# The last loop of a two-layer mixture block: adapter bias by ScalarE, one tile normalised at a time, quantisation products ahead of the root mean square

## The chip, the cores and the metric

The kernel runs on one core of one Trainium2 chip. The metric is device time in microseconds (us), the median of three runs.

## The reference

x is 8 sequences of 256 tokens with 256 features. Four sub-blocks are added to x in turn: a conditioned scan attention, a mixture of eight experts (top 2) and a shared one, then the two sub-blocks that this change touches and one more. What matters here:

```python
def adapter(x, ids):                       # weights picked per sequence
    z = relu(x @ down_w[ids] + down_b[ids])            # 256 -> 128
    y = x + z @ up_w[ids] + up_b[ids]                  # 128 -> 256
    return (y - mean(y)) * rsqrt(var(y) + 1e-5) * ln_g[ids] + ln_b[ids]

def bitlinear(x, w, g):
    r = g * (x * rsqrt(mean(x * x) + 1e-6))
    scale = 127 / clip(max(abs(r)), 1e-5)
    return (round(r * scale) / scale) @ ternary(w).T

q, k, v = (bitlinear(a, w, g) for w, g in ((wq, gq), (wk, gk), (wv, gv)))   # a: the adapter's output
att = softmax(causal(q @ k.T / 4))         # 16 heads of 16
x = x + bitlinear(att @ v, wo, go)
x = x + float8_linear(category_linear(x))
```

## The kernel before, in words

2048 tokens are four tiles of 512 (T), and a tile is two sequences; tokens lie on 128 partitions as NS = 4 rows of D = 256 features where the layout is by rows, features on partitions (DC = 2 chunks) where it is transposed. Tiles go in pairs. The two tiles of a pair are two `streams`, 0 and 1. Stream 0 has its buffers in `arena`, `small_a` and PSUM banks 0 to 3, stream 1 in the space of `expert_w` (named so in the trace), `small_b` and banks 4 to 7.

The program is written per engine: each engine has its own list of instructions, and semaphores tie them together. The order on an engine is thus the order of the text. First come the condition, the scan attention and the prompt pooling (two pairs), then the experts, and last a loop over the two pairs (`Fori(0, PAIRS)` on TensorE, ScalarE and VectorE) that calls `picked`, `adapter`, `attention` and `last_ffn`. Most steps of VectorE (`dve`) and ScalarE (`act`) go through a helper `step`, which counts a semaphore and, unless told otherwise, waits for the instruction that it just issued.

In the loop:

- `picked(t)` (VectorE, L1503 to L1520) weights the two expert rows that GpSimd gathered for each token and sums them. TensorE turns the sum (L2021), and VectorE adds it to x from the scratch memory: `x2_whole`.
- `adapter(t)` on TensorE (L2015) does, for stream 0 and then for stream 1: the turn, the narrow product `down_w` (`add_up`, L1740), the upper bias by a product of ones with one row (L2031), x turned back by a product with the identity (L2035), and the up product (L2039), which all add up in two banks. ScalarE forms the relu (L904) and the root of the variance (L908). VectorE forms the statistics of both streams (`row_stats`, L1146 to L1151) and then normalises each (L1528 to L1537).
- `attention(t)` forms the integers of q, k and v (g = 0, 1, 2). ScalarE first gives the root mean square (`mean_square`, L913 and L914). `to_integers` on VectorE then is: product with g (L1546), maximum of absolute values (L1549), four small steps (L1553 to L1562), multiplication by the scale (L1565), rounding (L1014). For q and k a diagonal of scales follows (L1577). TensorE turns the integers (L2046), spreads the diagonal by a product with ones (L2062) and multiplies by the ternary weights (L1740), ScalarE copies the turned integers (L924) and the spread scale (L929), and VectorE takes the product up with the scale (q: L1595, k: L1603, v: L1610). Attention proper follows, with TensorE, VectorE and ScalarE in turns over 12 steps a stream, and `to_integers` once more (g = 3) for the output product.
- SyncE loads each pair's adapter weights (L634) when the pair before has its `adapt_ready`.

`to_integers` works both streams in step, each instruction for stream 0 and then for stream 1:

```python
for u, s in enumerate(streams):
    dve.wait_ge(*done[u])
    done[u] = step(t, v.tensor_tensor(s.scaled_in, s.scaled_in,
                                     s.sm(212, NS)[:, :, None].broadcast_to([P, NS, D]), ALU.mult), wait=False)
```

## Time and profile before

| | |
|---|---|
| median of 3 runs | 1346.42 us (1345.52 to 1346.81) |
| the profiled execution, its own time | 1344.91 us |
| its span in the profile | 1343.0 us |
| TensorE (PE) busy | 1031.3 us, 77% |
| VectorE (DVE) busy | 797.3 us, 59% |
| ScalarE (ACT) busy | 473.4 us, 35% |
| mean granted TensorE clock | 0.861 of full |
| the last loop | from about 885 us to the end, two passes |

Shares over the whole span mix stages with different limits. What the change is worth is read in the last loop. A busy TensorE is a modelled one, since its matmuls are pipelined.

### The profile page before, as it was taken

The page shows a single profiled execution, that of the slowest core. Times are in us where ns is not written, and L with a number is a line of the kernel's source. Part 1 is how long each engine was busy: PE and PEld are TensorE (multiplying, and loading weights), DVE is VectorE, ACT ScalarE, POOL GpSimd, SP SyncE. Part 2 cuts the span into 40 slices and gives each one's busy share as a digit, 9 for nine tenths or more (in the row PEclk, how much of TensorE's full clock was granted, in tenths as well). Part 3 has the DMA queues.
Part 4 walks back from the last instruction along what each step waited for, and adds up shares of the span by engine and source line. Part 5 has one row for each costly group of instructions (what it writes and reads, how often), then busy time and mean ns, then how long its engine had stood idle before and what let it go on. Part 6 is the DMA issues. An engine that isn't in the chain of part 4 may idle for free.

```text
span 1343.0 us, 16428 instructions
## 1 busy us (share of the span) xinstructions
PE 1031.3 (77%) x5274; PEld 614.1 (46%) x5287; DVE 797.3 (59%) x1502; ACT 473.4 (35%) x804; POOL 68.9 (5%) x77
## 2 busy tenths in 40 slices
PE   3996775699967856997999999972599656259945
PEld 1682322366822323643666666541267434136633
DVE  4765996645459975332322332237967573887866
ACT  1314773322147833201222222202257711216751
POOL 0000000000000000071000000152000000000000
PEclk9997887789977877998999999976789976578977
DMA  6000000151320002072111111264000001000000
GB/s 239 1 1 1 0 1 0 63 180 40 142 94 0 1 1 79 16 296 84 43 47 47 43 45 45 88 186 124 3 1 2 1 23 43 0 1 2 2 1 32
DMA packets 37418, 67.68 MB, mean 50 GB/s; under 512 B 7481, under 2 KB 28002, under 8 KB 35810
## 3 DMA queue, kind: packets, MB, share of 16 engines
q1 hardware_dynamic: 27794, 45.27, 10.2%
q0 software_dynamic: 3792, 16.26, 3.2%
q10 hardware_dynamic: 5760, 5.25, 1.2%
q8 instruction: 39, 0.64, 0.2%
q14 instruction: 33, 0.27, 0.1%
HBM read 44.73 MB, written 22.02 MB: 50 GB/s over the span
## 4 chain that ended last, share of the span: by engine, by line
PE 58%; DVE 25%; issue 10%; ACT 5%; SPq 1%; DVEq 0%; DMA 0%; ACTq 0%
PE psum L1740 37%; PE psum L1793 4%; PE psum L2090 3%; PE psum L2102 3%; DVE expert_w L1210 2%; DVE arena L1210 2%; PE psum L1970 2%; PE psum L2120 1%; PE psum L1993 1%; SPq L537 1%; PE psum L2083 1%; ACT expert_w L943 1%; DVE arena L1296 1%; DVE expert_w L1296 1%; PE psum L1978 1%
## 5 line engine op out<-in xcount | busy, mean ns | idle before, releaser
L1740 PE MATMUL psum<-expert_w,arena 128*128 x640 | 221.7, 489 | 4.0 <-DVE arena L1500 2.3
L1740 PEld LDWEIGHTS psum<-expert_w,arena 128*128 128x128 f32 x640 | 116.0, 191 | 53.3 <-issue 45.2
L1491 DVE SCALAR_TENSOR_TENSOR arena<-arena,psum 128x512 f32<-128x512 f32 x40 | 27.5, 687 | 132.3 <-ACT arena L885 132.3
L2046 PE MATMUL psum<-ident_b,arena 128*128 128x128 bf16 x64 | 8.2, 308 | 99.2 <-DVE arena L1014 76.4
L1740 PE MATMUL psum<-arena,w_in 128*128 128x512 f32 (+1 forms) x72 | 51.7, 865 | 12.5 <-DVE arena L1284 12.5
L895 ACT ACTIVATE arena<-psum 128x256 f32<-128x256 f32 x40 | 15.3, 383 | 121.7 <-PE psum L1740 121.7
L2046 PEld LDWEIGHTS psum<-ident_b,arena 128*128 128x128 bf16 x64 | 6.2, 139 | 102.3 <-DVE arena L1014 77.7
L1740 PE MATMUL psum<-arena,expert_w 128*128 128x512 f32 (+1 forms) x112 | 44.5, 560 | 7.0 <-DVE arena L1678 3.9
L885 ACT ACTIVATE arena<-psum 128x512 f32<-128x512 f32 x40 | 23.9, 597 | 70.2 <-PE psum L1740 70.2
L1210 DVE SCALAR_TENSOR_TENSOR arena<-zpad_a,vecs,arena 128x512 f32<-128x512 f32 (+1 forms) x54 | 37.1, 738 | 18.4 <-ACT zpad_a L796 18.4
L1495 DVE SCALAR_TENSOR_TENSOR arena<-arena,psum 128x512 f32<-128x512 f32 x40 | 27.5, 687 | 33.3 <-PE psum L1740 33.3
L1740 PE MATMUL psum<-expert_w 128*128 128x256 f32 (+1 forms) x144 | 39.8, 428 | 4.1 <-DVE expert_w L1520 2.7
L1210 DVE SCALAR_TENSOR_TENSOR expert_w<-zpad_b,vecs,expert_w 128x512 f32<-128x512 f32 (+1 forms) x54 | 36.8, 739 | 9.3 <-ACT zpad_b L796 9.3
L1618 DVE TENSOR_REDUCE small_a<-psum 128x4 f32<-128x1024 f32 (+1 forms) x24 | 29.4, 1224 | 18.8 <-PE psum L2090 17.9
L1618 DVE TENSOR_REDUCE small_b<-psum 128x4 f32<-128x1024 f32 (+1 forms) x24 | 29.4, 1224 | 17.4 <-PE psum L2090 16.5
L1740 PEld LDWEIGHTS psum<-arena,w_in 128*128 128x128 f32 (+1 forms) x72 | 16.4, 246 | 44.8 <-issue 27.1
L1740 PEld LDWEIGHTS psum<-arena,expert_w 128*128 128x128 f32 x112 | 24.3, 221 | 26.0 <-issue 23.6
L1740 PE MATMUL psum<-expert_w,w_in 128*128 128x512 f32 (+1 forms) x72 | 36.1, 633 | 0.0
L1740 PEld LDWEIGHTS psum<-expert_w 128*128 128x128 f32 x144 | 27.0, 190 | 14.5 <-issue 8.4
L1470 DVE SCALAR_TENSOR_TENSOR arena<-arena,psum 128x512 f32<-128x512 f32 x16 | 11.0, 687 | 37.5 <-ACT arena L879 37.5
L943 ACT ACTIVATE arena<-psum,small_a 128x256 f32<-128x256 f32 x64 | 30.3, 474 | 4.7 <-ACT arena L951 2.3
L943 ACT ACTIVATE expert_w<-psum,small_b 128x256 f32<-128x256 f32 x64 | 30.3, 474 | 4.2 <-ACT expert_w L951 2.7
(551 smaller groups left out, 2212.1 us busy)
## 6 DMA issues: line engine op xcount, KB each, us to landing
expert_w<-in_expert_w POOLq DMA_DIRECT2D x5, 1536.0 KB, 13.3
expert_w<-in_expert_w SPq DMA_DIRECT2D x4, 1536.0 KB, 13.5
slot_in_scratch<-expert_w SPq DMA_DIRECT2D x1, 5120.0 KB, 19.1
arena<-slot_in_scratch SPq DMA_DIRECT2D x40, 128.0 KB, 2.0
slot_out_scratch<-arena ACTq DMA_DIRECT2D x40, 128.0 KB, 1.7
expert_w<-x_scratch SPq DMA_DIRECT2D x4, 512.0 KB, 5.4
expert_w<-in_cat_w SPq DMA_DIRECT2D x8, 256.0 KB, 3.7
x_scratch<-arena SPq DMA_DIRECT2D x3, 512.0 KB, 5.4
```

Of the source, the lines that this page charges most:

```text
L885: a(slot_h[q], psum[:, q, :], ACT.Tanh, scale=0.5).then_inc(slot_tanh.sem, 1)
L943: step(t, a(s.probs[bank][:, cols], s.bank(bank)[:, cols], ACT.Exp, bias=s.sm(320 + g.at + bank * g.per + j, 1)), probs_ready if end else ...
L1210: return step(t, v.scalar_tensor_tensor(acc, s.zpad[0:p, which, :, j:j + S], col("conv_k", TAPS * chunk + j, p), acc, ALU.mult, ALU.add), ...
L1296: step(t, v.tensor_tensor_scan(total[:, tokens], one.broadcast_to([P, S]), part[:, tokens], 0.0, ALU.mult, ALU.add), sums_ready if end els ...
L1491: v.scalar_tensor_tensor(slot_h[q], slot_h[q], 1.0, psum[:, q, :], ALU.add, ALU.mult) \
L1495: v.scalar_tensor_tensor(slot_g[q], slot_h[q], 0.5, psum[:, 2 + q, :], ALU.mult, ALU.mult) \
L1618: step(t, v.tensor_reduce(out=s.sm(320 + g.at, 2 * g.per), in_=s.bank(0, 2).rearrange("p a (j k) -> p (a j) k", j=g.per), axis=AX.X, op=AL ...
L1740: ins = mm(dst, lhs, rhs, start=k == 0, stop=k == len(pairs) - 1)
L1793: ins = mm(s.bank(c)[:, k * P:(k + 1) * P], s.scaled[d % 2][:, k, c * P:(c + 1) * P], powers[:, d, :], start=d == 0 and k == 0, stop=d == ...
L1970: ins = mm(psum[:, bank, :], down_weight(m, c), g_buf[:, m, :], start=m == 0, stop=m == FC - 1, skip_group_check=True)
L2090: ins = mm(s.bank(bank)[:, j * g.width:(j + 1) * g.width], s.q_t[lanes, four, g.s * P:(g.s + 1) * P], s.k_t[lanes, four, g.b * S:g.b * S + ...
L2102: ins = nc.tensor.transpose(streams[bank].bank(2)[:, k * P:(k + 1) * P], s.probs[bank][:, k * P:(k + 1) * P], w["ident"][:, :])
```

## The change

It touches the last loop only. The upper bias of the adapter no longer goes through TensorE: ScalarE adds it to x by features into a new buffer `xb`, and TensorE sums `xb` instead of x. TensorE's adapter is cut into three functions and its order over the streams is written out. VectorE finishes one stream's normalisation before it begins the next one's statistics, and applies gain and bias to four rows at once. `to_integers` is cut into `products`, `root_means` and `scales`, with the products ahead of the wait for the root mean square. For k and v ScalarE multiplies by the scale and adds the rounding constant (`scaled`), and VectorE subtracts the constant (`rounded`).

```diff
+                self.quant = [self.scaled_in, rows(17), self.scaled_in, self.scaled_in]
+                self.xb = chunks(11, 2)
...
-                    own(s.adapt_bu[:, b, :], "up_b", who, "a b d -> (a b) d", own_in[u])
+                    own(s.adapt_bu[:, b, :], "up_b", who, "a p c -> (a p) c", own_in[u])
...
             def adapter(t):
                 for u, s in enumerate(streams):
+                    act.wait_ge(x2_whole.sem, x2_whole.at(t, 1, u))
+                    act.wait_ge(own_in[u].sem, own_in[u].at(t, 6 * BT * 16))
+                    for b in range(BT):
+                        for c in range(DC):
+                            step(t, a(s.xb[:, c, b * S:(b + 1) * S], s.x[:, c, b * S:(b + 1) * S], ACT.Identity,
+                                      bias=s.adapt_bu[:, b, c:c + 1]), xb_ready if (b, c) == (BT - 1, DC - 1) else None)
                     act.wait_ge(pe_bottle.sem, pe_bottle.at(t, 1, u))
...
+                def scaled(g):
+                    at = (212, 220)[g - 1]
+                    for u, s in enumerate(streams):
+                        act.wait_ge(quant_asked.sem, quant_asked.at(t, g, u))
+                        for k in range(NS):
+                            row = s.quant[g][:, k, :]
+                            step(t, a(row, row, ACT.Identity, bias=col("magic"), scale=s.sm(at + k, 1)),
+                                 quant_scaled if k == NS - 1 else None)
+
                 for g in range(3):
...
+                    if g == 0:
+                        scaled(1)
+                        scaled(2)
...
-                    mean_square(t, s, s.head_out, s.scaled_in, rms_in)
+                    mean_square(t, s, s.head_out, s.rows(13), rms_in)
...
                     row_stats(t, s, s.token_banks(1), adapt_stats)
-                for u, s in enumerate(streams):
                     dve.wait_ge(adapt_std.sem, adapt_std.at(t, 1, u))
...
                     for k, op in ((0, ALU.mult), (1, ALU.add)):
-                        for b in range(BT):
-                            mine = s.attn_in[:, 2 * b:2 * b + 2, :]
-                            row = s.adapt_rows[:, k, b, :][:, None, :].broadcast_to([P, 2, D])
-                            step(t, v.tensor_tensor(mine, mine, row, op), adapt_ready if (b, k) == (1, 1) else None)
...
+                        row = s.adapt_rows[:, k, :, :][:, :, None, :].broadcast_to([P, BT, 2, D])
+                        step(t, v.tensor_tensor(mine, mine, row, op), adapt_ready if k else None)
...
+            def to_integers(t, g, rows, dst, at):
+                done = products(t, g, rows, 212)
+                root_means(t, 1 if g == 0 else 2)
+                scales(t, at, 212, done)
...
+            def rounded(t, g):
+                for u, s in enumerate(streams):
+                    dve.wait_ge(quant_scaled.sem, quant_scaled.at(t, g, u))
+                    dve.wait_ge(pe_int_t.sem, pe_int_t.at(t, g, u))
+                    step(t, v.tensor_scalar(s.int_rows, s.quant[g], MAGIC, None, ALU.subtract), int_ready)
...
             def attention(t):
                 dve.wait_ge(g_rows_in.sem, 16)
...
+                to_integers(t, 0, lambda s: s.attn_in, lambda s: s.int_rows, 224)
+                for u, s in enumerate(streams):
+                    step(t, v.tensor_scalar(s.sm(216, NS), s.sm(224, NS), qk_scale[:, 0:1], None, ALU.mult))
+                    diagonals(t, s, 216, diag_ready)
+                for u in (0, 1):
+
+                    dve.wait_ge(out_stored[u].sem, out_stored[u].at(t, 0))
+                scales(t, 228, 212, products(t, 1, lambda s: s.attn_in, 212), quant_asked)
+                scales(t, 232, 220, products(t, 2, lambda s: s.attn_in, 220), quant_asked)
+                rounded(t, 1)
...
+                rounded(t, 2)
...
-                    for b in range(BT):
-                        mm(s.bank(1 + b).rearrange("p (k d) -> p k d", k=2), w["ones"][0:1, 0:1].broadcast_to([1, P]),
-                           s.adapt_bu[:, b, :][:, None, :].broadcast_to([1, 2, D]), start=True, stop=False, skip_group_check=True)
...
+                picked_turned(0, streams[0])
+                narrow(0, streams[0])
+                picked_turned(1, streams[1])
+                wide(0, streams[0])
+                narrow(1, streams[1])
+                wide(1, streams[1])
```

The small steps of `scales` and the products are those of before, in the same order; what is left out of the diff is that cut, the three new semaphore names and the new column `magic` among the vectors.

How it moves instructions, at two places. On TensorE in the adapter, before (L2021 turns the gathered rows, L1740 is the narrow product, L2031 the bias, L2035 the sum with x, L2039 the up product; w_in holds stream 1's gathered rows):

```order
L2021 MATMUL psum<-ident,expert_w 128x128 x8
L2025 ISA
L1740 MATMUL psum<-arena,expert_w 128x256 x4
L2031 MATMUL psum<-expert_w,ones 128x512 x2
L2035 MATMUL psum<-ident,arena 128x128 x8
L2037 REGISTER_ALU
L2039 MATMUL psum<-expert_w,arena 128x256 x4
L2018 REGISTER_ALU
L2021 MATMUL psum<-ident,w_in 128x128 x8
L1740 MATMUL psum<-expert_w 128x256 x4
```

and with the change (L2054 turns, L1774 is the narrow product, L2070 the sum, L2074 the up product):

```order
L2054 MATMUL psum<-ident,expert_w 128x128 x8
L2060 ISA
L1774 MATMUL psum<-arena,expert_w 128x256 x4
L2051 REGISTER_ALU
L2054 MATMUL psum<-ident,w_in 128x128 x8
L2067 REGISTER_ALU
L2070 MATMUL psum<-ident,arena 128x128 x8
L2072 REGISTER_ALU
L2074 MATMUL psum<-expert_w,arena 128x256 x4
L1774 MATMUL psum<-expert_w 128x256 x4
```

The turn of stream 1 stands ahead of stream 0's sum and up product, and the bias products are gone.

On VectorE, from the last small steps of k to k's integers and q's result, before (L1565 multiplies by the scale, L1014 rounds, L1577 is k's diagonal, L1595 takes q up):

```order
L1562 TENSOR_TENSOR small_b<-small_b 128x4
L1564 REGISTER_ALU
L1565 TENSOR_TENSOR arena<-arena,small_a 128x1024
L1564 REGISTER_ALU
L1565 TENSOR_TENSOR expert_w<-expert_w,small_b 128x1024
L1568 REGISTER_ALU
L1014 TENSOR_SCALAR arena<-arena 128x1024
L1131 REGISTER_ALU
L1568 REGISTER_ALU
L1014 TENSOR_SCALAR expert_w<-expert_w 128x1024
L1131 REGISTER_ALU
L1577 TENSOR_SCALAR arena<-ident,small_a 128x128 x4
```

and with the change (L1570 is the product with g, L1573 the maximum, both now of v; they follow k's last small step L1589, and v's small steps and then k's rounding L1608 stand behind them):

```order
L1589 TENSOR_TENSOR small_b<-small_b 128x4
L1570 TENSOR_TENSOR arena<-arena,expert_w 128x1024
L1570 TENSOR_TENSOR expert_w<-expert_w 128x1024
L1572 REGISTER_ALU
L1573 TENSOR_REDUCE small_a<-arena 128x4
L1572 REGISTER_ALU
L1573 TENSOR_REDUCE small_b<-expert_w 128x4
L1579 REGISTER_ALU
L1580 TENSOR_TENSOR small_a<-small_a 128x4
L1579 REGISTER_ALU
L1580 TENSOR_TENSOR small_b<-small_b 128x4
L1582 REGISTER_ALU
```

The two multiplications by the scale have left VectorE, and v's products, maxima and small steps have come between k's small steps and k's rounding.

## Rows read from the trace of the kernel before

**Rows 1.** The page, chain that ended last: shares of the span by engine.

```profile
PE 58%; DVE 25%; issue 10%; ACT 5%; SPq 1%; DVEq 0%; DMA 0%; ACTq 0%
```

**Rows 2.** Timeline, adapter of stream 0: start us, us, engine, line, operation [idle before].

```profile
888.24 1.97 PE L2021 MATMUL psum<-ident,expert_w 128*128 128x128 f32 x8 [5.40 <-DVE expert_w L1516]
...
891.77 3.78 PE L1740 MATMUL psum<-arena,expert_w 128*128 128x256 f32 x8 [1.56 <-DVE arena L1520]
...
895.48 3.78 PE L2031 MATMUL psum<-expert_w,ones 1*128 1x512 f32 x4
895.59 0.98 ACT L904 ACTIVATE arena<-psum,expert_w 128x256 f32<-128x256 f32 x2 [17.47 <-PE psum L1740]
...
899.19 3.78 PE L2035 MATMUL psum<-ident,arena 128*128 128x128 f32 x16
...
902.76 2.61 PE L2039 MATMUL psum<-expert_w,arena 128*128 128x256 f32 x8
...
906.35 1.22 DVE L1520 TENSOR_TENSOR expert_w<-expert_w,psum 128x1024 f32<-128x1024 f32 x1 [11.73 <-issue]
...
1135.43 1.22 DVE L1520 TENSOR_TENSOR expert_w<-expert_w,psum 128x1024 f32<-128x1024 f32 x1 [11.35 <-issue]
```

**Rows 3.** Timeline, statistics and normalisation.

```profile
907.62 1.99 PE L1740 MATMUL psum<-expert_w 128*128 128x256 f32 x8 [1.37 <-DVE expert_w L1520]
...
909.25 0.28 DVE L1151 BATCH_NORM_AGGREGATE small_a<-small_a 128x2 f32<-128x6 f32 x3
...
910.65 1.28 ACT L908 ACT_TABLE_LOAD   x1
...
922.29 0.18 DVE L1528 RECIPROCAL small_b<-small_b 128x4 f32<-128x4 f32 x1
...
924.44 2.87 DVE L1537 TENSOR_TENSOR expert_w<-expert_w 128x512 f32<-128x512 f32 x4
```

**Rows 4.** Timeline, from the root mean square to the first small step of q.

```profile
929.89 0.18 DVE L1584 RECIPROCAL small_b<-small_b 128x4 f32<-128x4 f32 x1 [2.28 <-ACT small_b L914]
930.11 1.22 DVE L1546 TENSOR_TENSOR arena<-arena,expert_w 128x1024 f32<-128x1024 f32 x1
...
934.64 0.15 DVE L1553 TENSOR_TENSOR small_a<-small_a 128x4 f32<-128x4 f32 x1
```

**Rows 5.** Timeline, k and v.

```profile
941.67 1.23 DVE L1546 TENSOR_TENSOR arena<-arena,expert_w 128x1024 f32<-128x1024 f32 x1
...
947.07 1.22 DVE L1565 TENSOR_TENSOR arena<-arena,small_a 128x1024 f32<-128x1024 f32 x1
...
949.35 0.68 DVE L1014 TENSOR_SCALAR arena<-arena 128x1024 bf16<-128x1024 f32 x1
...
955.35 1.02 ACT L924 ACTIVATE arena<-psum 128x1024 bf16<-128x1024 bf16 x1 [9.42 <-PE psum L2046]
...
960.46 1.89 PE L1740 MATMUL psum<-arena,tern_qk 128*128 128x512 bf16 x8 [0.80 <-ACT arena L929]
...
967.69 2.29 DVE L1603 TENSOR_TENSOR arena<-psum,arena 128x2048 f32<-128x2048 f32 x1
...
970.13 1.01 PE L2046 MATMUL psum<-ident_b,arena 128*128 128x128 bf16 x8 [6.05 <-DVE arena L1603]
```

**Rows 6.** Timeline, heads to the small steps of the output's integers.

```profile
1063.93 0.42 DVE L1646 TENSOR_TENSOR expert_w<-psum,small_b 128x256 f32<-128x256 f32 x1
...
1069.87 0.18 DVE L1667 RECIPROCAL small_b<-small_b 128x4 f32<-128x4 f32 x1 [2.31 <-ACT small_b L914]
...
1074.62 0.15 DVE L1553 TENSOR_TENSOR small_a<-small_a 128x4 f32<-128x4 f32 x1
```

**Rows 7.** Busy time by stretches of 5 us: us, PE, PEld, DVE, ACT, POOL busy, granted clock, DMA.

```profile
900.00:905.00 5.00, 5.00 (x21) 4.63 (x21) 0.00 (x0) 0.00 (x0) 1.01 (x1) 0.58 0.20 56
985.00:990.00 5.00, 5.00 (x31) 3.71 (x28) 3.14 (x3) 1.65 (x2) 0.00 (x0) 0.50 0.00 0
1035.00:1040.00 5.00, 5.00 (x53) 3.42 (x50) 3.73 (x5) 3.75 (x8) 0.00 (x0) 1.00 0.02 5
```

More of the change, by code:

```diff
@@ L246, in __init__ @@
                 self.cat_w = part(2048, 1024, "p (b c n) -> p b c n", b=BT, c=DC)
[L247 removed]
+                self.adapt_bu = own[:, 3072:3072 + BT * DC].rearrange("p (b c) -> p b c", b=BT)
                 self.adapt_bd = own[:, 3584:3584 + BT]
@@ L1532, in adapter, with root_means, products @@
                     dve.wait_ge(own_in[u].sem, own_in[u].at(t, 6 * BT * 16))
+                    mine = s.attn_in.rearrange("p (b k) d -> p b k d", b=BT)
                     for k, op in ((0, ALU.mult), (1, ALU.add)):
-                        for b in range(BT):
-                            mine = s.attn_in[:, 2 * b:2 * b + 2, :]
-                            row = s.adapt_rows[:, k, b, :][:, None, :].broadcast_to([P, 2, D])
-                            step(t, v.tensor_tensor(mine, mine, row, op), adapt_ready if (b, k) == (1, 1) else None)
-            def to_integers(t, g, rows, dst, at):
+                        row = s.adapt_rows[:, k, :, :][:, :, None, :].broadcast_to([P, BT, 2, D])
+                        step(t, v.tensor_tensor(mine, mine, row, op), adapt_ready if k else None)
+            def root_means(t, k):
+                for u, s in enumerate(streams):
+                    dve.wait_ge(rms_in.sem, rms_in.at(t, k, u))
+                    step(t, v.reciprocal(s.sm(208, NS), s.sm(204, NS)))
+            def products(t, g, rows, inv):
                 row = g_rows[:, g, :][:, None, :].broadcast_to([P, NS, D])
@@ L1545, in to_integers, with scales @@
                 for u, s in enumerate(streams):
[L1546 removed]
+                    done[u] = step(t, v.tensor_tensor(s.quant[g], rows(s), row, ALU.mult), wait=False)
                 for u, s in enumerate(streams):
                     dve.wait_ge(*done[u])
[L1549 removed]
+                    done[u] = step(t, v.tensor_reduce(out=s.sm(inv, NS), in_=s.quant[g], axis=AX.X, op=ALU.max,
                                                      apply_absolute_value=True), wait=False)
+                return done
+            def scales(t, at, inv, done, asked=None):
                 for u, s in enumerate(streams):
                     dve.wait_ge(*done[u])
[L1553 removed]
+                    done[u] = step(t, v.tensor_tensor(s.sm(inv, NS), s.sm(inv, NS), s.sm(208, NS), ALU.mult), wait=False)
                 for u, s in enumerate(streams):
                     dve.wait_ge(*done[u])
[L1556 removed]
+                    done[u] = step(t, v.tensor_scalar(s.sm(at, NS), s.sm(inv, NS), 1e-5, 1.0 / 127, ALU.max, ALU.mult), wait=False)
                 for u, s in enumerate(streams):
                     dve.wait_ge(*done[u])
[L1559 removed]
+                    done[u] = step(t, v.reciprocal(s.sm(inv, NS), s.sm(at, NS)), wait=False)
                 for u, s in enumerate(streams):
                     dve.wait_ge(*done[u])
[L1562 removed]
+                    done[u] = step(t, v.tensor_tensor(s.sm(inv, NS), s.sm(inv, NS), s.sm(208, NS), ALU.mult), asked, wait=False)
+                return done
+            def to_integers(t, g, rows, dst, at):
+                done = products(t, g, rows, 212)
+                root_means(t, 1 if g == 0 else 2)
+                scales(t, at, 212, done)
                 for u, s in enumerate(streams):
@@ new lines, in attention @@
+                    step(t, v.tensor_scalar(s.sm(216, NS), s.sm(224, NS), qk_scale[:, 0:1], None, ALU.mult))
[5 more added lines that the diff above has]
+                rounded(t, 1)
+                for u, s in enumerate(streams):
+                    dve.wait_ge(pe_scale.sem, pe_scale.at(t, 1, u))
+                    diagonals(t, s, 228, diag_ready)
+                    dve.wait_ge(pe_q.sem, pe_q.at(t, 1, u))
+                    dve.wait_ge(scale_ready.sem, scale_ready.at(t, 1, u))
+                    step(t, v.tensor_tensor(s.q_t, s.bank(0, 4), s.qk_scale_b[:, None, :].broadcast_to([P, 4, T]),
+                                            ALU.mult), q_ready)
@@ L1599, in attention @@
+                rounded(t, 2)
+                for u, s in enumerate(streams):
+                    step(t, v.tensor_scalar(s.sm(232, NS), s.sm(232, NS), w_scale[:, 2:3], None, ALU.mult))
                 for u, s in enumerate(streams):
                     dve.wait_ge(pe_k.sem, pe_k.at(t, 1, u))
-                    dve.wait_ge(out_stored[u].sem, out_stored[u].at(t, 0))
                     step(t, v.tensor_tensor(s.k_t, s.bank(0, 4), s.qk_scale_b[:, None, :].broadcast_to([P, 4, T]), ALU.mult),
@@ L1663, in attention @@
                     quotients(NM - 1, u, s)
-                for u, s in enumerate(streams):
-                    dve.wait_ge(rms_in.sem, rms_in.at(t, 2, u))
-                    step(t, v.reciprocal(s.sm(208, NS), s.sm(204, NS)))
                 to_integers(t, 3, lambda s: s.head_out, lambda s: s.y_rows, 236)
@@ L2015, in adapter, with picked_turned @@
             def adapter(t):
-                for u, s in enumerate(streams):
+                def picked_turned(u, s):
                     pe.wait_ge(picked_sum.sem, picked_sum.at(t, 1, u))
@@ L2023, in adapter, with narrow @@
                     ins.then_inc(pe_picked_t.sem, 1)
+                def narrow(u, s):
                     pe.wait_ge(x2_whole.sem, x2_whole.at(t, 1, u))
@@ L2271, in setup_arrays @@
     put("fbias", chunk_cols(f["L1_ffn_bias"], DC))
-    for name, value in (("eps5", 1e-5), ("eps6", 1e-6), ("half_pi", np.pi / 2), ("zero", 0.0)):
+    for name, value in (("eps5", 1e-5), ("eps6", 1e-6), ("half_pi", np.pi / 2), ("zero", 0.0), ("magic", MAGIC)):
         put(name, np.full((P, 1), value, np.float32))
```

40 lines of the change are left out of this document (10 added, 30 removed).

## The prediction

> **What bounds the kernel now.** I read the chain of waits first: 58% of it is TensorE and 25% VectorE, so stages differ and each must be read by itself [rows 1]. The change touches only the last loop, which runs twice from about 885 us on, so I then read the timeline of its first pass, stage by stage, and last the granted clock by stretches. Both tiles of a pair are worked by the same engines, stream 0 under the name arena and stream 1 under expert_w.
>
> In the adapter TensorE does everything of stream 0 before it turns the gathered rows of stream 1 [rows 2]: narrow products from 891.77, the bias product with ones (L2031), the sum with x (L2035), the up products (L2039). So VectorE stands idle for 11.73 us before it can add stream 1's rows at 906.35, and does so again (11.35) in the second pass. The releaser is shown as "issue", but its turn by TensorE had just ended (L2039 ended at 905.37, the next turn is 1 us long), so TensorE is what it waited for. TensorE runs at the lower of its two clocks (1.2 GHz) up to about 904: the same eight matmuls take 3.78 us at 891.77 and 1.99 at 907.62 [rows 2, 3]. After that VectorE carries the chain: statistics of both streams, both normalisations, then the integers of q, k and v. TensorE and ScalarE wait for it. In k, the first product of TensorE ends at 962.35 but VectorE takes it up at 967.69, being busy with v [rows 5]. Before the integers of q and of the output, VectorE idles while ScalarE forms the root mean square (2.28 us shown ahead of 929.89, 2.31 ahead of 1069.87) [rows 4, 6].
>
> **The change, part by part.** All is per pair; both passes have the same order, and I take the first for both.
>
> *Adapter.* Removed on TensorE: 4 one-row bias matmuls a pair, 3.78 us for stream 0 at the lower clock [rows 2]. Moved: stream 1's turn (8 transposes, 1.97 us at the lower clock) goes ahead of stream 0's sum and up products. Added on ScalarE: 8 additions of the bias on 128x256. No row shows one. The nearest are its two 128x256 with a bias, 0.98 us for both, so 0.49 each [rows 2]; below it I take 0.42, and above it 0.75 as an allowance for a second pointer operand and for the wait after each. I take 0.5. The walk, in times of the trace: narrow(0) 891.77 to 895.55, turn(1) to 897.5, VectorE adds x(1) until 898.8 (1.22), ScalarE has x(0) with its bias by 893.8 and x(1) by 900.9, both in time. Sum(0) takes 3.78, until 901.3; the clock is at 0.58 over 900 to 905 [rows 7], which puts its rise at about 904.2, so up(0) ends at 904.7. Then at the full clock narrow(1) 1.99 to 906.7, sum(1) and up(1) 1.9 each to 910.5. Statistics of stream 0, some 1.9 us (before, from x's end at 907.57 to 909.53) [rows 3], end at 906.7. A new wait comes here: VectorE now wants stream 0's standard deviation at once, and ScalarE has first stream 1's two relus (0.98, to 907.7), then a table load of 1.28 and the root, to 909.3. So 2.6 us are lost where none were. One tile's normalisation was 5.02 us (922.29 to 924.44 + 2.87); its four 128x512 products and sums (2.87) become two of 128x1024 (1.22 each), so 4.6. Stream 0 is ready at 914.0, stream 1's statistics at 915.9, its root at 916.3, and stream 1 at 920.9 against 927.31: **6.4 us** gained. Were the clock to stay low throughout, narrow(1) would end 2.2 us later and the gain be 4.0.
>
> *Products ahead of the root mean square.* Before, 7.33 us pass from stream 1 ready (927.31) to the first small step of q (934.64): ScalarE's squares, then two products and two maxima, 4.53 from 930.11 [rows 4]. After, the products start at once: 4.53 + 0.1, and the two reciprocals behind them some 0.4; the squares and root (done 2.6 us after 927.31, when the reciprocal of 929.89 started) fit under them. 5.0 in place of 7.3: **2.3 us**. At the end the same: stream 1's heads are ready at 1064.35, the last root came just before 1069.87 and the first small step at 1074.62, with products and maxima (4.53) between. They now lie beside ScalarE's squares, so the small steps begin at about 1070.1, behind the last reciprocal: **4.5 us** [rows 6].
>
> *k and v.* Removed on VectorE: four multiplications of 128x1024, a pitch of 1.14 each (2.28 from 947.07 to 949.35). Added on ScalarE: 16 of 128x256, 0.5 each, 8 us in two batches. But the order changes too: v's products and scales (5.40, as k's from 941.67 to 947.07) now come ahead of k's rounding. So k's rounding starts at 941.67 + 2 x 5.40 = 952.5, not 949.35, and q's result and k's transposes come 3.1 us **later**. k's first product ends at 962.35 + 3.1 = 965.4. VectorE has only roundings left, is free by 962.6, and takes k up at 965.5 instead of 967.69: **2.2 us**. Of 4.56 us taken off VectorE half is given back, since TensorE's k product is late next. ScalarE's first batch must end by 952.5 (5.4 us for 8: up to 0.67 each), its second, from 952.5, by the copy of k's transposes at 955.35 + 3.1 = 958.4 (0.74 each). At 0.5 neither binds [rows 5].
>
> Here a rule speaks against the change. The row: VectorE multiplies a whole tile of 128x1024 in 1.22 us, ScalarE would need four times 0.5. The Trainium skill (ScalarE: Activation LUTs, Rules for kernel authors) says to give additions and multiplications to VectorE. Per instruction the trace agrees, but the multiplication is on VectorE's chain and ScalarE waits there. The page's price, an estimate from its fixed and per-element figures, is 0.49 us with one pointer operand and 0.59 with two, by which the sum stays what it is.
>
> *At nothing.* The upper bias is loaded with two columns per partition instead of a row (8 loads in all); it is issued long before its use, and if it came late each pass would lose that. The root's scratch moves to other rows: no time. The wait for stored results moves from k's result to before k's products, some 30 us ahead, and 20 us after the stores were issued. The last integers' rounding is unchanged, as is all of attention between.
>
> The sum is 6.4 + 2.3 + 2.2 + 4.5 = 15.4 us a pair, 30.8 for two. The profiled execution took 1344.91 us (span 1343.0), so 1314.1; the median of the runs is 1.5 above it, so I forecast **1315.6**.
>
> **The rivals.**
> 1. *The clock gains as well.* Today 7.8 us lie between the end of k's first product (962.35) and v's first transposes (970.13) [rows 5], and attention opens at 0.50 (985 to 990) [rows 7]. With k 3.1 later and v 2.2 earlier that becomes 2.5, so the upper clock could last through v (1 us a pair) and the opening of attention (5 us at 0.50 cost some 2.5, up to 4 in a pair). Against: inside attention's opening are idle gaps of its own. Gain up to 4 a pair: 1308. The Trainium skill (TensorE: Matmul & The Clock Gate, Part 1) has an idle array fall back to the lower clock; the rows here agree in that, and by the page the shorter gap favours this rival.
> 2. *ScalarE or the clock is late.* If a scaling costs 0.9, the second batch starts at 954.3 and ends at 961.5, so the copy of k's transposes is 3 us late, and 6 in two pairs: 1322. If TensorE stays low in the adapter, 2.4 a pair: 1320.
> 3. *The change does not do what it says:* stream 1's sum waits for its own x from memory, not for TensorE. Speaks for it that the profile names no releaser for that wait; against, that the sum came 0.1 us behind the turn's end in both passes. Only the first pass could lose, at most the 6.4: 1322.
> 4. *Slower.* The changed stages move where attention meets TensorE's clock. If attention ran at the lower clock, each us of it in which TensorE is busy would cost about half. The gain of 30.8 is gone at 62 us more at 0.50, of the 2 x 94 us from v's transposes (970.13) to the last heads (1064.35) [rows 5, 6]; at 80 us more the time would be 1315.6 + 40 = 1356. Against: TensorE is busy 5.00 of 5 at 1.00 from 1035 to 1040 [rows 7], with no row of that stretch changed.
>
> **How the numbers follow.** Forecast 0.60 (1312 to 1319), clock gains 0.15, late ScalarE or clock 0.17, change without its effect 0.04, slower 0.03, and 0.01 for no difference. The range, 1305 to 1324, takes in the forecast and most of the first two rivals. Below 0.2% (2.7 us) a measurement of this kernel can't tell a change from none. Faster 0.96, same 0.01, slower 0.03.
>
> **What would show it.** Right: VectorE's 11.7 us gap ahead of the sum of stream 1 is about 2; a gap of some 2.7 us ahead of the first normalisation, ended by ScalarE; no gap before the small steps of q; k's rounding 11 us after its products began, k's result waiting for TensorE; at the end a gap below 1 us where 2.3 stood twice. Wrong: ScalarE's 128x256 scaling above 0.67 us with VectorE waiting on it, the clock at 0.50 inside attention, or the two new 128x1024 forms far above 1.22.

## The result, and the profile after

The change took 1303.38 us in the median of 4 runs (1297.83 to 1304.19), the kernel before, beside it, 1346.07 (1345.52 to 1346.81). The ratio is 0.9674, with an interval of 0.9646 to 0.9701. 42.7 us are gained where 30.8 were forecast, and the time is 1.6 us below the range. The profiled execution's span is 1301.2 us (before 1343.0).

From both timelines each pass can be cut at the same events. An event is the start of the named instruction of VectorE; times are in us, first pass / second pass.

| stretch | before | change | gain | forecast a pair |
|---|---|---|---|---|
| start of the kernel to x of stream 0 | 890.41 | 889.74 | 0.7 | 0 |
| x of stream 0 to the first small step of q | 44.23 / 43.85 | 32.29 / 31.37 | 11.9 / 12.5 | 8.7 |
| to attention's first maximum | 44.17 / 44.18 | 41.29 / 41.04 | 2.9 / 3.1 | 2.2 |
| to the last heads of stream 1 | 85.12 / 83.53 | 82.02 / 85.12 | 3.1 / -1.6 | 0 |
| to the first small step of the output | 10.69 / 10.68 | 6.25 / 6.25 | 4.4 / 4.4 | 4.5 |
| the rest of the pass | 45.26 / 40.88 | 44.85 / 40.98 | 0.4 / -0.1 | 0 |
| sum | | | 41.8 | 30.8 |

"The rest of the pass" runs to the next pass's x of stream 0, in the second pass to the end of the span.

The chain of waits has shifted little: TensorE and VectorE have larger shares of a shorter span, "issue" a smaller one.

```profile
PE 59%; DVE 27%; issue 7%; ACT 5%; SPq 1%; DVEq 0%; DMA 0%; ACTq 0%
```

The second row of the table holds most of it. The timeline of the change there, as in [rows 2, 3] (start and duration in us, engine, line; in brackets the idle time before it and what ended it):

```profile
889.74 1.22 DVE L1543 TENSOR_TENSOR arena<-expert_w,psum 128x1024 f32<-128x1024 f32 x1 [2.22 <-PE psum L2054]
891.10 3.78 PE L1774 MATMUL psum<-arena,expert_w 128*128 128x256 f32 x8 [1.56 <-DVE arena L1543]
892.36 2.13 ACT L911 ACTIVATE arena<-arena,expert_w 128x256 f32<-128x256 f32 x4
894.67 1.92 PE L2054 MATMUL psum<-ident,w_in 128*128 128x128 f32 x8
896.38 2.13 PE L2070 MATMUL psum<-ident,arena 128*128 128x128 f32 x16
896.68 1.22 DVE L1543 TENSOR_TENSOR expert_w<-expert_w,psum 128x1024 f32<-128x1024 f32 x1 [2.74 <-issue]
898.35 1.89 PE L2074 MATMUL psum<-expert_w,arena 128*128 128x256 f32 x8
902.00 0.98 ACT L915 ACTIVATE expert_w<-psum,expert_w 128x256 f32<-128x256 f32 x2 [1.93 <-PE psum L1774]
903.00 1.28 ACT L919 ACT_TABLE_LOAD   x1
904.30 0.30 ACT L919 ACTIVATE small_a<-small_a,vecs 128x4 f32<-128x4 f32 x1
904.70 0.18 DVE L1550 RECIPROCAL small_a<-small_a 128x4 f32<-128x4 f32 x1 [2.58 <-ACT small_a L919]
914.03 2.48 DVE L1558 TENSOR_TENSOR expert_w<-expert_w 128x1024 f32<-128x1024 f32 x2
921.37 0.18 DVE L1563 RECIPROCAL small_b<-small_b 128x4 f32<-128x4 f32 x1
922.03 0.16 DVE L1580 TENSOR_TENSOR small_a<-small_a 128x4 f32<-128x4 f32 x1 [0.48 <-DVE small_b L1563]
```

The gap of 11.73 us ahead of x of stream 1 has become 2.74. The new wait for ScalarE is there, 2.58 us (forecast 2.6). But the sum with x, 16 matmuls at 896.38, takes 2.13 us and not 3.78, and the up products behind it 1.89 and not 2.61 [rows 2]: TensorE is at its upper clock already. The windows of the same stretch say so (length, then busy us of PE, PEld, DVE, ACT and POOL with their instructions, the granted clock, DMA share and GB/s), first of the change:

```profile
890.00:895.00 5.00, 3.90 (x10) 3.08 (x11) 3.78 (x9) 3.40 (x6) 3.75 (x4) 0.50 0.52 177
895.00:900.00 5.00, 5.00 (x32) 4.82 (x31) 1.22 (x1) 2.83 (x6) 3.78 (x5) 0.83 0.34 96
900.00:905.00 5.00, 5.00 (x33) 4.62 (x32) 2.07 (x11) 2.60 (x5) 3.78 (x5) 1.00 0.34 105
```

then of the kernel before:

```profile
895.00:900.00 5.00, 5.00 (x10) 1.97 (x9) 0.00 (x0) 0.95 (x2) 4.04 (x4) 0.50 0.34 105
```

Both have PE busy for 5.00 of 5 us from 895 to 900, but before, TensorE ran only 10 matmuls there, most of the time the one-row product with ones, and stayed at 0.50. The two levels are 0.50 and 1.00, so 0.83 over 5 us means that some two thirds of them were at 1.00; with shorter windows the clock rises at 896.75, 5.65 us after the narrow product of stream 0 started. Before, it rose at 904.2, 12.4 us after it.

In k and v, to be read against [rows 5]:

```profile
934.61 2.50 ACT L937 ACTIVATE arena<-arena,vecs,small_a 128x256 f32<-128x256 f32 x4 [1.29 <-DVE small_a L1589]
942.58 2.50 ACT L937 ACTIVATE expert_w<-expert_w,vecs,small_b 128x256 f32<-128x256 f32 x4
952.77 2.29 DVE L1640 TENSOR_TENSOR arena<-psum,arena 128x2048 f32<-128x2048 f32 x1 [2.35 <-PE psum L1774]
955.21 0.61 PE L2088 MATMUL psum<-ident_b,arena 128*128 128x128 bf16 x8 [0.82 <-DVE arena L1640]
```

A scaling by ScalarE has a pitch (from one start to the next) of 0.625 us, below the limit of 0.67, and k's result now waits 2.35 us for TensorE, where the forecast had 2.9. At the output [rows 6] the small steps follow 6.25 us after the last heads:

```profile
1045.34 0.42 DVE L1683 TENSOR_TENSOR expert_w<-psum,small_b 128x256 f32<-128x256 f32 x1
1045.80 1.22 DVE L1570 TENSOR_TENSOR arena<-arena,expert_w 128x1024 f32<-128x1024 f32 x1
1051.29 0.18 DVE L1563 RECIPROCAL small_b<-small_b 128x4 f32<-128x4 f32 x1 [0.79 <-ACT small_b L925]
1051.59 0.17 DVE L1580 TENSOR_TENSOR small_a<-small_a 128x4 f32<-128x4 f32 x1
```

The stretch of attention, which the change doesn't touch, gained 3.1 us in the first pass and lost 1.6 in the second. The granted clock accounts for both: within it TensorE was at 0.50 for some 10 us before and 3 with the change in the first pass, 7 and 10 in the second. The same holds over all runs below, the kernel before and the change included, two passes each: 3 us at 0.50 go with 82.0 to 82.3 us of attention, 7 with 83.1 to 83.7, 10 with 85.1 to 85.2.

### The profile page after: what moved, and what is told of

It reads as the page before. It is cut to its first block, busy times and chain, and to the rows that moved or that the text cites. A ratio compares the mean times of both kernels' runs of the same rounds, so it can differ in the third digit from the quotient of the medians.

```text
span 1301.2 us, 16486 instructions
## 1 busy us (share of the span) xinstructions
PE 1010.6 (78%) x5270; PEld 605.6 (47%) x5271; DVE 787.1 (60%) x1486; ACT 500.8 (38%) x852; POOL 69.5 (5%) x77
## 4 chain that ended last, share of the span: by engine, by line
PE 59%; DVE 27%; issue 7%; ACT 5%; SPq 1%; DVEq 0%; DMA 0%; ACTq 0%
PE psum L1774 38%; PE psum L1827 4%; PE psum L2132 3%; PE psum L2144 3%; DVE expert_w L1234 3%; DVE arena L1234 3%; PE psum L2004 2%; PE psum L2162 1%; PE psum L2027 1%; SPq L542 1%; DVE arena L1320 1%; PE psum L2125 1%; DVE expert_w L1320 1%; ACT expert_w L967 1%; DVE arena L1313 1%
## 5 line engine op out<-in xcount | busy, mean ns | idle before, releaser
L1774 PE MATMUL psum<-expert_w,arena 128*128 x640 | 221.7, 490 | 3.9 <-DVE arena L1524 2.3
L1774 PEld LDWEIGHTS psum<-expert_w,arena 128*128 128x128 f32 x640 | 116.2, 192 | 53.0 <-issue 44.8
L1774 PE MATMUL psum<-arena,w_in 128*128 128x512 f32 (+1 forms) x72 | 48.8, 822 | 13.3 <-DVE arena L1308 13.3
L890 ACT ACTIVATE arena<-psum 128x512 f32<-128x512 f32 x40 | 23.9, 597 | 70.2 <-PE psum L1774 70.2
L1774 PE MATMUL psum<-arena,expert_w 128*128 128x512 f32 (+1 forms) x112 | 44.5, 561 | 7.0 <-DVE arena L1712 3.9
L1774 PE MATMUL psum<-expert_w 128*128 128x256 f32 (+1 forms) x144 | 39.6, 427 | 1.4 <-ACT expert_w L874 1.4
L1774 PE MATMUL psum<-expert_w,w_in 128*128 128x512 f32 (+1 forms) x72 | 37.2, 649 | 0.0
L1774 PEld LDWEIGHTS psum<-arena,expert_w 128*128 128x128 f32 x112 | 24.4, 221 | 25.9 <-issue 23.6
L1774 PEld LDWEIGHTS psum<-arena,w_in 128*128 128x128 f32 (+1 forms) x72 | 16.1, 243 | 42.4 <-issue 22.8
L884 ACT ACTIVATE arena<-psum 128x512 f32<-128x512 f32 x16 | 9.6, 597 | 60.7 <-PE psum L1774 60.7
L1774 PEld LDWEIGHTS psum<-expert_w 128*128 128x128 f32 x144 | 27.3, 190 | 11.3 <-issue 8.4
```

The lines of the kernel that those rows point to most:

```text
L890: a(slot_h[q], psum[:, q, :], ACT.Tanh, scale=0.5).then_inc(slot_tanh.sem, 1)
L1774: ins = mm(dst, lhs, rhs, start=k == 0, stop=k == len(pairs) - 1)
```

## The experiments

"Rise" is the time from the start of stream 0's narrow product to the rise of TensorE's clock, first / second pass; "adapter stretch" is the second row of the table above. Before: rise 12.4 / 11.7, adapter stretch 44.23 / 43.85. Change: rise 5.65 / 3.75, adapter stretch 32.29 / 31.37.

**Bias by ScalarE alone**, in the kernel before, with TensorE's old order (ScalarE's additions and `xb` come in as in the change):

```diff
...
-                    for b in range(BT):
-                        mm(s.bank(1 + b).rearrange("p (k d) -> p k d", k=2), w["ones"][0:1, 0:1].broadcast_to([1, P]),
-                           s.adapt_bu[:, b, :][:, None, :].broadcast_to([1, 2, D]), start=True, stop=False, skip_group_check=True)
+                    pe.wait_ge(xb_ready.sem, xb_ready.at(t, 1, u))
...
```

> The kernel before with one part of the change: the upper bias added to x by ScalarE, TensorE's order over the streams as before. Theory (the product of one row with ones keeps TensorE at its lower clock, so without it the clock rises 4 to 6 us after the narrow product of stream 0 starts, not 12): the sum of stream 1's x starts about 5 us earlier and the second bias product's 2 us go too, 7 us a pair, ratio about 0.989. Rival (the clock rises where it did, and the order of the streams brought it forward in the changed kernel): 1.5 us ahead of stream 1's sum and 2 us behind it, 3.5 us a pair, ratio 0.995.

Measured 1330.34 us (1329.64 to 1331.33), ratio 0.9891 [0.9874, 0.9908]. Rise 5.6 / 4.8, adapter stretch 37.18 / 36.78: shorter by 7.1 us a pair, more than the product's own time.

**The bias product kept on TensorE, but over 128 rows.** The bias is loaded to all partitions and the stationary side is the identity in place of ones, so matmuls and columns are as many as before:

```diff
-                        mm(s.bank(1 + b).rearrange("p (k d) -> p k d", k=2), w["ones"][0:1, 0:1].broadcast_to([1, P]),
-                           s.adapt_bu[:, b, :][:, None, :].broadcast_to([1, 2, D]), start=True, stop=False, skip_group_check=True)
+                        mm(s.bank(1 + b).rearrange("p (k d) -> p k d", k=2), w["ident"][:, :],
+                           s.adapt_bu[:, b, :][:, None, :].broadcast_to([P, 2, D]), start=True, stop=False, skip_group_check=True)
```

> The kernel before with its bias product on 128 rows: the bias is loaded to all partitions and the stationary operand is the identity. Number, columns and order of the matmuls stay, only the rows in use change from 1 to 128. Theory (one row keeps the clock low): the clock rises about 5 us after the narrow product's start instead of 12, the rest up to stream 1's sum runs in half the time, 3 to 4 us a pair, ratio about 0.994 to 0.995. Rival (rows don't matter, only that TensorE is busy): the clock rises at the same place as before and the ratio is 1.000.

1335.29 us (1332.83 to 1336.19), ratio 0.993 [0.9913, 0.9947]. Rise 5.7 / 5.4, adapter stretch 40.25 / 40.10. Its timeline:

```profile
891.32 3.78 PE L1740 MATMUL psum<-arena,expert_w 128*128 128x256 f32 x8 [1.56 <-DVE arena L1520]
894.89 2.93 PE L2031 MATMUL psum<-expert_w,ident 128*128 128x512 f32 x4
897.65 1.95 PE L2035 MATMUL psum<-ident,arena 128*128 128x128 f32 x16
902.30 1.22 DVE L1520 TENSOR_TENSOR expert_w<-expert_w,psum 128x1024 f32<-128x1024 f32 x1 [8.14 <-issue]
```

and its windows, to be held against the row of before above, which has 0.50 there:

```profile
895.00:900.00 5.00, 5.00 (x24) 3.38 (x23) 0.00 (x0) 0.95 (x2) 3.77 (x5) 0.80 0.33 101
900.00:905.00 5.00, 3.63 (x22) 3.04 (x21) 2.58 (x5) 0.00 (x0) 2.54 (x3) 1.00 0.26 66
```

The number of rows differs, and what comes with it: the stationary operand is the identity, which loads 128 rows, and the bias is loaded to all partitions. These were not told apart. Count, columns and order of the matmuls are the same. The clock rises 6.7 and 6.3 us earlier, and that is worth 3.9 us a pair. Leaving the product out as well (the run above) is worth another 3.2.

**TensorE's new order alone**, one-row product kept:

```diff
...
+                picked_turned(0, streams[0])
+                narrow(0, streams[0])
+                picked_turned(1, streams[1])
+                wide(0, streams[0])
+                narrow(1, streams[1])
+                wide(1, streams[1])
```

> The kernel before with TensorE's new order in the adapter (stream 1's rows turned ahead of stream 0's bias, sum and up products), the bias product of one row kept, VectorE and ScalarE as before. Theory: VectorE's gap ahead of stream 1's sum falls from 11.7 to about 3 us, but the clock still rises only some 4 to 5 us after stream 0's bias product has ended, up(1) ends about where it did, and VectorE with its old order waits for that: 0 to 1 us a pair, ratio 0.999 to 1.000. Rival (the order brings the clock forward): up(1) ends 5 us or more earlier, ratio 0.992 or less.

1337.42 us (1333.25 to 1339.68), ratio 0.9949 [0.993, 0.9968]. I missed: the adapter stretch is 40.93 / 40.29, 3.3 and 3.6 us shorter. With the order the clock rises earlier too (5.6 / 4.2); stream 1's turn, over all 128 rows, now comes between the narrow and the one-row product. In the second pass the clock fell again although TensorE was busy for 2.00 of every 2 us: 1.00 over 1120 to 1122, where the one-row product ran, 0.67 over 1122 to 1124, 0.50 over 1124 to 1126, and 0.98 again from 1126 on. How much of the 3.3 and 3.6 us is the clock and how much the order by itself, this run doesn't tell.

**The change with the one-row bias product back on TensorE**, a mirror of the first edit:

> The changed kernel with the bias back on TensorE as a product of one row. Theory: the clock rises late again (about 12 us after the narrow product's start), stream 1's normalisation ends 5 to 7 us later than in the changed kernel, in each pass: about 1314 to 1317 us, which is what the prediction's walk with a rise at 904 gave. Rival (the order did it): only the bias products' own time is lost, 1.5 to 2.5 us a pair, about 1307 us.

1309.92 us (1307.67 to 1311.09), ratio 0.9737 [0.972, 0.9754], between the two forecasts. The rise comes early (5.5 / 3.9), but in the second pass the clock falls again at about 1108.0, 0.6 us after the one-row product has ended and within the sum with x, and is back at about 1111.4:

```profile
1105.40 1.98 PE L2061 MATMUL psum<-expert_w,ones 1*128 1x512 f32 x4
1107.31 3.17 PE L2065 MATMUL psum<-ident,arena 128*128 128x128 f32 x16
...
1106.00:1108.00 2.00, 2.00 (x10) 1.00 (x9) 0.79 (x1) 0.00 (x0) 0.00 (x0) 1.00 0.00 0
1108.00:1110.00 2.00, 2.00 (x12) 2.00 (x11) 0.00 (x0) 0.00 (x0) 0.00 (x0) 0.51 0.04 8
1110.00:1112.00 2.00, 2.00 (x9) 1.73 (x8) 0.00 (x0) 0.00 (x0) 0.00 (x0) 0.64 0.00 0
1112.00:1114.00 2.00, 2.00 (x11) 1.77 (x10) 1.22 (x4) 0.00 (x0) 0.00 (x0) 1.00 0.00 0
```

TensorE is busy for all of it. This is what the order alone did in its second pass. Adapter stretch 34.27 / 35.20.

**The same with the product over 128 rows** (the edit of the second experiment in the change):

> The changed kernel with the bias on TensorE again, but on 128 rows (bias loaded to all partitions, identity as the stationary operand). If one row is what let the clock fall again in the second pass of the run that kept the one-row product, it stays at 1.00 here from its rise on in both passes, and from x to q's first small step the passes take 32.3 to 34.3 us, where one row gave 34.3 and 35.2. Rival (any further 4 us of products do the same): the clock falls in a pass here too.

1304.66 us (1303.51 to 1304.89), ratio 0.9703 [0.9669, 0.9737]. The clock rises at 5.5 / 4.0 and doesn't fall, adapter stretch 33.94 / 33.21. So in the change's order the one row costs 0.3 and 2.0 us, and having the product at all 1.7 and 1.8.

**Products and maxima ahead of the root mean square, alone**, in the kernel before:

```diff
...
+                if g in (0, 3):
+                    root_means(t, 1 if g == 0 else 2)
...
```

> The kernel before with one part of the change: products and maxima ahead of the wait for the root mean square, for q and for the output, and the root's scratch in other rows. By the prediction's walk 2.3 us a pair for q and 4.5 for the output, 13.6 us in all, ratio 0.990. Rival (ScalarE's squares and VectorE's products slow each other when they read the same rows at once): the products take over 1.22 us each and the ratio is 0.993 or more.

1325.55 us (1323.35 to 1326.63), ratio 0.9865 [0.9837, 0.9892]. 4.45 us a pair at the output, 2.2 in the first pass's adapter stretch (42.04), as expected; the products still take 1.22 us each, so the rival falls. In all it gained 18 us where 13.6 were expected. The second pass's adapter stretch is 37.88, some 4 us more gain: there the clock rose 3.8 us after the narrow product started, 0.1 us after the one-row product began, and stayed up over it. Why it rose so early, with nothing changed ahead of it in TensorE's adapter, is not shown.

```profile
1121.37 2.02 PE L2032 MATMUL psum<-expert_w,ones 1*128 1x512 f32 x4
...
1120.00:1123.00 3.00, 3.00 (x8) 1.33 (x6) 0.50 (x2) 0.95 (x2) 0.00 (x0) 0.75 0.00 0
1123.00:1126.00 3.00, 3.00 (x21) 2.60 (x21) 0.00 (x0) 0.00 (x0) 0.00 (x0) 1.00 0.03 5
```

**The change with k and v scaled by VectorE**, in the old order:

```diff
-                rounded(t, 1)
...
+                for g in range(3):
+                    to_integers(t, g, lambda s: s.attn_in, lambda s: s.int_rows, 224 + 4 * g)
...
```

> The changed kernel with k and v scaled and rounded by VectorE as before, in the order of before; adapter and root mean square as changed. If the part was worth what the prediction's walk gave it (2.2 us a pair) or what the two traces show between q's first small step and attention's first maximum (2.9 and 3.1), this stretch takes 44.2 us again and the time is 5 to 6 us above the changed kernel's, give or take the 3 us by which attention and the last product differ with the clock. Rival (the 4.6 us of multiplications taken off VectorE count in full): 9 us.

1304.21 us (1302.24 to 1305.16), ratio 0.9698 [0.9663, 0.9732]. The stretch from q's small step to attention lengthens as expected, to 44.37 / 44.10 (3.1 a pair). But the second pass's attention takes 82.02 us where it took 85.12 in the change, and the output's tail (from its small step to stream 1's last result) 33.3 where it took 36.5. The median is within 1 us of the change's, where 5 to 6 were expected, give or take 3. By the ratios, each to the kernel before beside it, the two differ by some 3 us, and their intervals overlap, so the total can't tell 0 from the expected 5.

**The change with VectorE's old order in the adapter**, statistics of both streams first:

```diff
+                for u, s in enumerate(streams):
                     dve.wait_ge(adapt_std.sem, adapt_std.at(t, 1, u))
```

> The changed kernel with VectorE's old order over the streams in the adapter: statistics of both, then both normalisations. From the changed kernel's trace: stream 0's statistics end at 902.1, stream 1's can start at 905.5, when its up product ends, and end at 907.4; both roots are long ready or ready at once, and the two normalisations take 4.6 each, until 916.6. In the changed kernel it was 916.5. So VectorE's order is worth nothing: same time within 2 us, 1302 to 1305 us, with the gap of 2.6 us (ended by ScalarE) replaced by one of 3.4 (ended by TensorE). Rival (one tile at a time is what makes the gain): over 3 us a pair slower, 1309 us or more.

1309.29 us (1307.24 to 1309.91), ratio 0.9744 [0.9717, 0.977]. The adapter stretch is 32.50 / 31.33, the change's own: the new order of VectorE is worth nothing there, as expected. Yet the run is 6 us longer where at most 2 were expected, all behind the adapter: above all the first pass's attention (85.17 / 85.18 against 82.02 / 85.12), and in the first pass the output's tail, 36.2 us where it was 34.0. As that could be chance, both were **run again on one chip**:

> The changed kernel with VectorE's old order over the streams once more, beside the changed kernel itself on one chip. The first run of it was 6 us slower than the changed kernel had been, though from x to q's first small step its passes took the same 32.5 and 31.3 us; the excess lay in attention (85.2 twice) and behind it, where no instruction differs. Theory (that excess is where TensorE's clock happens to fall, and moves from execution to execution): on one chip the two medians differ by under 3 us, and in the profile the stretches of attention take one of the values seen before (82.0, 83.5 or 85.1). Rival (VectorE's order has a lasting cost behind the adapter): 5 us or more again, with attention at 85 in both passes.

> The changed kernel itself once more. Its four first times lay from 1297.8 to 1304.2. Theory (the clock's fall differs from execution to execution): ratio 0.966 to 0.971 to the kernel before, the adapter stretch 32.3 and 31.4 us as in the first profile within 0.5, attention at one of 82.0, 83.5 or 85.1 in each pass. Rival (the first profile was typical in all stages): attention 82.0 and 85.1 again.

1307.85 us (1306.96 to 1311.42), ratio 0.9728 [0.971, 0.9746], against 1303.58 (1298.70 to 1304.02), 0.9691 [0.9676, 0.9705]. The difference stands, against my theory that it moves from execution to execution: 4.3 us in the medians, and the fastest of the one is 2.9 above the slowest of the other. (The change's profile is of its fastest execution.) In the profiles attention again takes 85.11 / 85.12 against 82.02 / 83.40, and the tail 36.25 / 36.23 against 33.34 / 33.40. The windows, of the old order first, then of the change:

```profile
930.00:935.00 5.00, 4.52 (x18) 2.06 (x18) 5.00 (x13) 2.53 (x4) 0.00 (x0) 0.59 0.01 4
...
970.00:975.00 5.00, 5.00 (x32) 3.88 (x32) 3.14 (x3) 2.04 (x3) 0.00 (x0) 0.50 0.00 0
975.00:980.00 5.00, 5.00 (x42) 3.44 (x41) 3.20 (x4) 1.82 (x3) 0.00 (x0) 0.65 0.00 0
```

```profile
930.00:935.00 5.00, 3.88 (x16) 1.64 (x17) 5.00 (x13) 3.35 (x5) 0.00 (x0) 0.99 0.00 0
...
970.00:975.00 5.00, 5.00 (x53) 3.34 (x52) 4.06 (x4) 2.15 (x3) 0.00 (x0) 0.89 0.00 0
975.00:980.00 5.00, 5.00 (x62) 3.48 (x64) 4.06 (x5) 3.89 (x7) 0.00 (x0) 1.00 0.02 5
```

The work from 970 on is the same and TensorE is busy in both. Attention opens at 964.4 in the old order and at 962.5 in the change, and the clock comes up 14.1 and 8.6 us after that. TensorE is at 0.50 for 10 us of attention in both passes of both runs of the old order, and for 3 and 7 us in the change run beside it. So the lower clock is what the longer attention costs; why the old order of VectorE goes with it stays open.

**The change with the root's table loaded early**, by a one-value root ahead of ScalarE's adapter part and ahead of its wait for the heads:

```diff
+                step(t, a(sm(624, 1), col("zero"), ACT.Sqrt))
```

> The changed kernel with a root of one value ahead of ScalarE's adapter part and one ahead of its wait for the heads, so that the table load (1.28 us) happens while ScalarE is idle. The first removes 1.28 us from stream 0's wait for its deviation (2.6 us), the second up to 0.9 us from the wait ahead of the last reciprocal. 2 us a pair, about 1299 us. Rival (VectorE is then held by stream 1 only): under 1 us a pair.

1296.63 us (1293.53 to 1297.42), ratio 0.9647 [0.9619, 0.9674], against 0.9674 and 0.9691 in the two measurements of the change. Adapter stretch 31.02 / 30.42, output's small step at 5.79 instead of 6.25: 1.1 and 0.5 us a pair. The profile's span is 5.6 us below the change's; 3.1 of it lie in the tail of the second pass (33.4 in place of 36.5), which the edit doesn't touch; attention's two passes together are equal (83.69 + 83.49 and 82.02 + 85.12). So of the total only some 3 us are shown to be the edit's. The Trainium skill (ScalarE: Activation LUTs, What ACT_TABLE_LOAD costs) gives 1.28 us for the load and another 1.38 for a drain. The load's 1.28 agrees, but in the change the relu ends at 902.98, the load starts at 903.00 and the root at 904.30, so no drain is seen, and the trace decides.

**The same, with TensorE kept busy** by products of the identity with a constant in its idle times (22, 72 and 38 of them, here the call for the 72; they compute nothing that is used):

```diff
+                busy(3, FILL_B)
```

> The changed kernel with the early root tables, and with products of the identity with a constant (128 rows, 512 columns, results overwritten later) put into three idle times of TensorE in each pass: 22 ahead of the first turn, 72 behind the adapter, 38 behind the heads. Theory (what the change gained beyond the forecast is time at the upper clock, and more of it is to be had): narrow, turn and sum of the adapter start at 1.00, q's transposes and diagonal product take half, the output product and the category products too; some 4 us in the adapter, 1 to 2 at q, 2 to 3 at the output, a pair, about 1280 us. Rival (VectorE's chain covers TensorE's time by now): under 3 us a pair, 1290 us or more.

1292.92 us (1291.83 to 1296.30), ratio 0.9626 [0.9589, 0.9663], the lowest of all, though its interval overlaps that of the run above. Rise 3.1 us in the first pass, and in the second the clock is up from the start. Its timeline and windows:

```profile
1093.60 1.99 PE L1777 MATMUL psum<-arena,expert_w 128*128 128x256 f32 x8 [1.56 <-DVE arena L1546]
1096.50 1.09 PE L2061 MATMUL psum<-ident,w_in 128*128 128x128 f32 x8 [0.91 <-DVE w_in L1542]
1097.69 1.22 DVE L1546 TENSOR_TENSOR expert_w<-expert_w,psum 128x1024 f32<-128x1024 f32 x1 [1.24 <-issue]
...
1090.00:1095.00 5.00, 2.49 (x15) 2.10 (x16) 3.49 (x9) 1.35 (x3) 0.00 (x0) 1.00 0.01 2
```

The adapter stretch is 29.90 / 29.39, only 1.0 to 1.1 us below the run above, although the clock rose 2.6 and 4.4 us earlier: the time came out as the rival had it. TensorE now stands idle ahead of stream 1's turn until VectorE has the gathered rows ready (the 0.91 us ended by L1542), so VectorE holds up the adapter there.

## Why the prediction was right or wrong

- **Adapter, 6.4 us: mis-sized, and this is the step that failed.** The waits and their order came out as the walk had them; its term for TensorE's clock did not. The walk carried the rise at 904.2 over from the trace before ("the clock is at 0.58 over 900 to 905") into a program in which TensorE's work ahead of it was another one. It rose at 896.75, so sum and up products of stream 0 ended at 900.24 and not 904.7. Stream 1 was ready 26.77 us after x of stream 0 (889.74 to 916.51) in place of 36.90 (890.41 to 927.31), 10.1 us instead of 6.4. With the second pass at 12.5 for the whole stretch, adapter and q together gave 24.4 where 17.4 were forecast: 7.0 of the 11.0 us missing. The rest is 1.6 in k and v, 1.5 in attention, 0.7 ahead of the first x of stream 0, where nothing was changed. The experiments show where the earlier rise comes from: the same product over 128 rows brings it forward, at 3.9 us a pair with no matmul saved, and so does the new order (3.3 and 3.6 us, with what the order itself saves). The wait for ScalarE and the price of a normalisation were as forecast (2.58 against 2.6; 2.48 against 2.44 for the two whole-tile operations). A bias addition took 0.53 where 0.5 stood.
- **Products ahead of the root mean square: right.** 1.8 us at q in the change (2.2 alone), forecast 2.3; in the change VectorE waits 0.48 between the second reciprocal and the small step. At the output 4.4, forecast 4.5.
- **k and v, 2.2: right in kind, 0.8 too small a pair.** v's transposes took 0.61 us at the upper clock (1.01 before), a part of rival 1. Scaling on VectorE again cost the whole 3.1 in its stretch. But in the total only 1 us (by the medians) to 3 (by the ratios) of this part's 6 is seen, as the change's second pass had the longer attention and tail.
- **At nothing:** loads and stores, as forecast: DMA has 0% of the chain. A table load (1.28 us at 891.07), for which the prediction had no term, now stands directly ahead of the bias additions, where before it ran in idle time ahead of the relu (876.84). It is hidden: the additions end at 894.5 and the sum with x starts at 896.38, in the second pass at 1101.2 and 1102.34.
- **Rivals.** The first, that the clock gains as well, is what happened, but not where it was placed: most of it in the adapter, not from v on. In attention it gave 3.1 us in the first pass and took 1.6 in the second. The second rival (late ScalarE, late clock) fell at 0.625 us a scaling and with the early rise; the third fell with the 11.7 us gap. The fourth's mechanism, changed stages that move where attention meets the clock, is real, but small: those 1.6 us in the change's second pass, and 4 to 6 us between the two orders of VectorE.

## What to carry to other kernels

When an edit changes what TensorE does ahead of the rise of its clock, don't take the time of the rise from the trace before: work the sum out once with the rise as before and once with it as early as other stages of the trace show it, and let the range hold both. A one-row product (a bias spread by ones) between idle time and long products is worth replacing: by full rows it gave 3.9 us a pair in the old order and 0.3 and 2.0 in the new one. To put it behind full-row work is not enough: with the new order the clock rose early but fell again in the second pass, in both runs that had the one-row product there. A part's worth in its own stretch is not its worth in the total: k and v gave 3.1 us a pair in the one and 0.4 to 1.6 in the other.

## What the runs showed that was not expected

- TensorE, busy by the profile, did not always get the upper clock. With one-row matmuls directly behind the narrow product it stayed at 1.2 GHz for 12.4 and 11.7 us, with the same matmuls over 128 rows 5.7 and 5.4. In the two runs with the one-row product in the new order it fell again in the second pass, just behind that product and with TensorE busy throughout (1.00 to 0.51 and 0.50). The Trainium skill (TensorE: Matmul & The Clock Gate, Part 1) ties the clock to how busy the array has been; here the busy time of the profile was 5.00 of 5 us at either level, so that figure alone doesn't tell when the clock rises. In the second pass of "products first" it rose as the same product began and stayed up, and what decides between these cases was not settled.
- The changed kernel's attention took 82.0, 83.4 or 85.1 us, by how long TensorE was at the lower clock in it, and its executions lie from 1297.8 to 1304.2. A difference of some 5 us between two edits of this kernel can thus lie in a stretch that neither edit touches, and may still come back in a second measurement, as with the two orders of VectorE. What the edit itself does is read from its own stretch.
